# Moving three scale instructions behind the kept part, and two dummy counts ahead of the attention groups

### Which function is being tuned?

```python
def step(h, xs):                       # 64 steps, one after the other
    xzt, xrt, xht = xs
    z = sigmoid(xzt + h @ U_z + vz)
    r = sigmoid(xrt + h @ U_r + vr)
    hh = tanh(xht + r * h @ U + vh)
    return (1.0 - z) * h + z * hh
...
scores = einsum('bqh,bkh->bqk', Q, K) * scale          # Q, K, V from the states
attn = softmax(where(causal, scores, -inf))
x = x + einsum('bqk,bkh->bqh', attn, V) @ W_o
...
expert_out = einsum('bsd,eod->bseo', values * weights, W_experts) + b_experts
x = x + einsum('bseo,bse->bso', expert_out, router_weights)   # top 2 of 8
```

### What was edited?

Of the expert chain, `expert_exponent` stays at the end of step 6 of a round; `expert_scale` (three instructions on one column of 128 values, with a semaphore wait inside) goes into step 7, between kept and zc. The eight dummy matmuls ahead of the first transposed probabilities become one, and the three behind them become two.

```diff
                 dve.wait_ge(s_z, t + 1)
                 dve.scalar_tensor_tensor(kept[:], update[:], 1.0, state(s), ALU.subtract, ALU.mult)
+                if s == 2 * GS - 1:
+                    expert_scale(i)
...
                     if s == GS + 2:
                         expert_exponent(i)
-                        expert_scale(i)
...
             last.then_inc(s_late_spread, 1)
-            keep_busy(8, banks[2])
+            keep_busy(1, banks[2])
             transpose_probs(0)
-            keep_busy(3, banks[2])
+            keep_busy(2, banks[2])
             attend(0, behind=False)
```

### Where does the old version spend its time?

One profiled execution on the slowest core, in us unless ns is written; L12 is line 12 of the kernel. 1 busy time (PEld: TensorE's weight loads), 2 busy tenths in 40 slices (PEclk: granted clock), 3 DMA queues, 4 the chain that ended last, 5 costly groups with the idle time before them and its releaser, 6 DMA issues.

```text
span 469.6 us, 12283 instructions
## 1 busy us (share of the span) xinstructions
PE 451.5 (96%) x4236; PEld 331.4 (71%) x4236; DVE 342.1 (73%) x1238; ACT 186.0 (40%) x583; POOL 11.7 (2%) x40
## 2 busy tenths in 40 slices
PE   8899999999999999999988999899999999999996
PEld 4789999999999999998668887444444444444442
DVE  2877777777777676777747775599977776677766
ACT  2646556565656556564467774311000000100000
POOL 4000000000000000000000000010000000000000
PEclk9999999999999999999999999999999999999999
DMA  7381001000100100000110000001100000000000
GB/s 267 88 290 49 25 25 45 22 22 22 45 22 22 45 22 22 0 25 13 47 44 1 2 2 1 0 1 45 35 34 22 22 22 31 25 22 22 22 28 29
DMA packets 18232, 17.98 MB, mean 38 GB/s; under 512 B 2328, under 2 KB 17440, under 8 KB 18208
## 3 DMA queue, kind: packets, MB, share of 16 engines
q1 hardware_dynamic: 18208, 17.66, 11.6%
HBM read 13.33 MB, written 4.19 MB: 37 GB/s over the span
## 4 chain that ended last, share of the span: by engine, by line
PE 83%; DVE 9%; ACT 4%; issue 1%; DMA 1%; SPq 0%; DVEq 0%; POOL 0%; ACTq 0%; POOLq 0%
PE bank L1581 33%; PE bank L1282 14%; PE bank L1278 13%; PE bank L1287 11%; PE bank L1312 4%; ACT probs L660 2%; DVE x1l L1016 2%; PE bank L1503 1%; DMA rows<-in_u 1%; PE bank L1236 1%; PE bank L1473 1%; PE bank L1594 1%; DVE row_max L1006 1%; ACT reset L599 1%; ACT x1h L672 1%
## 5 line engine op out<-in xcount | busy, mean ns | idle before, releaser
L1581 PE MATMUL bank<-we_hi,x1h 128*128 128x512 f16 x256 | 97.4, 380 | 0.9 <-DVE acc_b L1183 0.6
L1581 PE MATMUL bank<-we_hi,x1l 128*128 128x512 f16 x256 | 97.0, 379 | 0.0
L1581 PE MATMUL bank<-we_lo,x1h 128*128 128x512 f16 x256 | 97.0, 379 | 0.0
L1183 DVE SCALAR_TENSOR_TENSOR acc_b<-bank,coef,acc_b 128x256 f32<-128x256 f32 x120 | 56.8, 477 | 27.2 <-ACT acc_b L688 27.2
L1282 PE MATMUL bank<-rh,u_cand 128*128 128x64 f32 x504 | 68.6, 279 | 1.9 <-DVE rh L913 1.0
L1282 PEld LDWEIGHTS bank<-rh,u_cand 128*128 128x128 f32 x504 | 61.0, 191 | 11.0 <-DVE rh L913 11.0
L921 DVE SCALAR_TENSOR_TENSOR zc<-cand,update 128x64 f32<-128x64 f32 x126 | 28.3, 225 | 46.2 <-ACT cand L606 46.2
L688 ACT COPY acc_b<-bank 128x256 f32<-128x256 f32 x32 | 11.7, 373 | 116.7 <-PE bank L1594 116.7
L1278 PE MATMUL bank<-seq_hi,w_hi 128*128 (+1 forms) x180 | 55.5, 309 | 0.0
L1278 PE MATMUL bank<-seq_hi,w_lo 128*128 (+1 forms) x180 | 55.4, 308 | 0.0
L599 ACT ACTIVATE reset<-bank,rz_scale 128x64 f32<-128x64 f32 x126 | 32.7, 310 | 45.8 <-PE bank L1287 45.8
(11 more groups left out here) (215 smaller groups left out, 721.6 us busy)
## 6 DMA issues: line engine op xcount, KB each, us to landing
stage<-in_xT SPq DMA_DIRECT2D x16, 256.0 KB, 2.5
rows<-in_x SPq DMA_DIRECT2D x4, 1024.0 KB, 6.9
out<-acc_a SPq DMA_DIRECT2D x32, 128.0 KB, 1.7
we_stage<-in_weT SPq DMA_DIRECT2D x8, 256.0 KB, 2.9
rows<-in_c SPq DMA_DIRECT2D x1, 768.0 KB, 4.6
rows<-in_w SPq DMA_DIRECT2D x2, 384.0 KB, 6.6
rows<-in_u SPq DMA_DIRECT2D x1, 512.0 KB, 5.5
u_cand<-in_u SPq DMA_DIRECT2D x1, 256.0 KB, 7.2
```

Source lines behind the costliest of these rows:

```text
L1183: dve.scalar_tensor_tensor(odd_sum, pair[:, D:2 * D], coef[:, bass.ds(j * E + 2 * q + 1, 1)], odd_sum, ALU.mult, ALU.add).then_inc(s_pair_ ...
L1581: last = pe.matmul(bank[:], x[:, bass.ds(j * D + k * P, P)], w[:, k, cols], start=(n == 0), stop=(n == KC * SPLITS - 1))
```

### How fast was the old version?

| | us |
|---|---|
| median of 3 runs | 470.57 (470.55 to 470.79) |
| profiled execution's own time | 471.54 |
| its span | 469.6 |
| PE busy in the span | 451.5 (96%) |
| DVE busy | 342.1 (73%) |
| ACT busy | 186.0 (40%) |
| dummy matmuls, line 1236, x42 | 12.1 busy |

### What happened to the run time?

Run time went down by 0.5%.

The changed kernel takes 468.75 us (median of 6 runs, 467.87 to 469.04) against 470.68 us before (6 runs, 470.55 to 471.15). The ratio is 0.995, with a 95% interval from 0.9941 to 0.996. Of 470.68 us that ratio is 2.35 us less, between 1.9 and 2.8; the two medians lie 1.93 us apart, inside that interval. The profiled span falls from 469.6 to 466.9 us, and the granted TensorE clock is 1.00 over the span in both, the higher of its two levels (2.4 GHz).

The account below looks back on a forecast made before the run. TensorE was taken as busy nearly throughout the scan, losing time only to late rh, and in attention as held by dummies. 1.4 + 1.2 = 2.6 us off 470.57 gave 468.0 us, range 467.2 to 469.4.

Parts of the forecast that it names:

- The scan term: Recurrent scan: rh starts about 0.2 us sooner in one step of eight rounds, 8 x 0.17 = 1.4 us less.
- The new place costs nothing: Behind kept, VectorE idles 0.89 us before zc; the three scale instructions fill about 0.4 us of it, at no cost.
- The dummy term: First attention group: with one dummy ahead, the transposes follow the probabilities at once, about 1.2 us earlier.
- The gain reaches the end: Copy to probsT, next exponentials and weighing of values follow one another, ScalarE being free, so the 1.2 us should last.
- the dummies left behind the transposes would not delay the weighing: First attention group: the two dummies left behind the transposes are shorter than the copy to probsT, adding nothing.
- The slower path, a falling clock: First attention groups: fewer dummies lower the granted clock, costing about 5 us, ending near 473 us; chance of slower 0.04.

### Why was the prediction right, and where its sizes were off?

**The cause.** The kernel became about 2.35 us faster (1.9 to 2.8) for two separate reasons of about equal size. In the scan, the reset-times-state product rh no longer waits for VectorE in one step of each round: in the six rounds of the loop that step falls from 3.54 to 3.35 us, and with the scale instructions moved alone the scan's stretch of the trace is 1.3 us shorter. In the first attention group, the transposes of the probabilities no longer wait behind seven dummies in TensorE's order: with that count alone changed, the group's stretch falls from 6.54 to 5.22 us. The stretch behind both is 226.8 us with either, both or none.

**The scan term, 8 x 0.17 = 1.4 us: right in its cause, wrong in its count, and near in size by luck.** The prediction read the step with the chain against the step before it, said that the whole excess was rh's delay, and took eight rounds alike. The cause holds: with three further instructions put in the old place, a step in the loop grew by as much as they took (0.34 us, 3.54 to 3.88). The count does not. Six rounds gave 0.19 us each. The first, written out, gave 0.09 (3.45 to 3.36), as rh was less late there. The last gave nothing: TensorE was still at matmuls of the queries, keys and values, and the candidate products started 1.68 us into the step before and after. That is 1.2 us, and the excess read a little small (0.17 for 0.19) made up for part of the two rounds counted too many. The scan's stretch shows 1.3 us, good to about 0.2; the timing of this part alone gave 1.04 us (0.56 to 1.55).

**The new place costs nothing: right.** The prediction put 0.4 us of work into 0.89 us of idle time. About 0.18 us of that idle time belonged to the delay itself and went away with it (a step without the chain idles 0.71 us there); with the chain in it, 0.35 us were left. Three further instructions put behind kept (the kept part of the state) used those up, and the kernel took 468.34 us, no longer than the changed kernel's 468.75.

**The dummy term, 1.2 us: right in its cause, mis-sized by 0.1 us.** The prediction took the time from the end of the probabilities, at 240.10, to the weight load of the transposes, at 241.32. The first of their matmuls started only at 241.53, behind the last dummy; in the changed kernel the probabilities end at 238.70, and weight load and matmul both start at 238.75. The stretch, and ScalarE's idle time ahead of the copy that follows (2.07 to 0.75 us), show 1.32 us. Seven dummies fewer are more than that: eight took 1.89 us, of which the last lasts 0.38 (a single dummy in the changed kernel), so they follow each other every (1.89 - 0.38) / 7 = 0.216 us, and seven hold TensorE for 1.51 us. The other 0.19 us is not gained, as the transposes now wait for the probabilities. The Trainium skill (TensorE: Matmul & The Clock Gate, "Wait — 56ns, not 53.3ns?") gives 215.7 ns from start to start for matmuls of 512 columns at full clock, and the trace agrees.

**The gain reaches the end: right.** The prediction had the copy to probsT, the next exponentials and the weighing follow one another, so that nothing would take the gain back. They moved with the transposes, and the stretch behind them kept its 226.8 us. It also held that the dummies left behind the transposes would not delay the weighing: its first weight load comes 0.05 us behind the copy with two of them and with three.

**The slower path, a falling clock: did not come.** The prediction gave a small chance to a clock that falls for want of dummies. With seven dummies fewer, and with eight fewer in the changed kernel, the granted clock stays at 1.00, the 2.4 GHz level, from 234 to 250 us. The transposes came forward into the place of the dummies; TensorE's weight loads idled 0.36 us ahead of the transposes and 0.74 us ahead of the weighing.

**The time, 468.0 us, came 0.75 us too low,** inside the range of 467.2 to 469.4. The prediction started from 470.57 us (three runs), and six runs of the kernel before gave 470.68, which is 0.11 of it. The rest is that the medians lie 1.93 us apart, where the sum was 2.6. The terms do not account for that: the two stretches of the traces are 1.3 us shorter each, 2.6 together, and the interval of the timed runs (1.9 to 2.8) holds the sum. Single runs of the changed kernel differ by 1.2 us (467.87 to 469.04). One thing that can move the time is seen in the traces: the first reduce over the spread expert range starts between 39.7 and 40.5 us in six executions, one of each kernel, whose code ahead of it differs in nothing that acts there. So the time ahead of the scan's changed steps varies by up to 0.8 us. Whether that made the median come out higher is open, as the timed runs leave no such rows.

### What carries over to other kernels?

For a short instruction off the critical path, look first at its place in its engine's order: find the stretch where that engine waits for another, and move it there. Three one-column instructions cost 1.2 to 1.3 us over the scan ahead of rh (reset times state) and nothing behind kept. Compare a step with its neighbour from start to start, for a busy share of 96% hid both losses, and do it in every round before multiplying: here the first and the last round paid less than those of the loop. Count dummy matmuls against the wait that they fill: each one past its end delays the real work behind it.

### What did the runs show of the hardware that was not expected?

VectorE's instructions on one column of 128 values last 0.15 us each, but their distance from start to start depends on whether the second waits for the first. In the changed kernel it is 0.18 us from line 892 to line 895, where a semaphore holds the second back for the result of the first (122.29 to 122.47), and 0.10 us from line 895 to line 897, where there is no wait (122.47 to 122.57), so that the two overlap. In the first and the last round, which are written out, the distance without a wait is only 0.07 us (41.78 to 41.85), and the one with a wait is the same 0.18; in the kernel before, the way from line 892 to rh is 0.32 us there (40.79 to 41.11) against 0.40 in the loop (121.95 to 122.35), which is why rh was less late in these two rounds. What makes the distances longer in the loop is not separated by these runs. The Trainium skill (VectorE: DVE Perf Modes, "The DRAIN you can't avoid") says of eight copies, 13.88 us with a semaphore after each as with one after the last alone, that the semaphore costs nothing extra. Those copies last 1.7 us each, an estimate from that figure; for these short instructions the trace differs, at 0.08 us more in the loop where the second waits, and the measurement decides.
